# A fused adapter, linear-attention and int8 feed-forward kernel: the last chunk's down product, transposes, maxima and residuals get other banks and engines, and all engines' queues a new order

## The diff under test

In the last chunk alone: the y rows are transposed by PE into the banks of `ps_front` and copied by DVE, where a DMA transposed them (`last_y_transposes`, `last_y_copy`); odd tiles take a second bank for the down product (in `ps_gu`) and for the transposes of the hidden rows (in `ps_front`); maximum, reciprocal, factor and scale are made for each tile, where they were made for two (`last_max`, `last_floor`, `last_recip`, `last_factor`, `last_scale`); the product of the last tile (`last_hidden`), the second low half of x1 (`last_x1_low`) and the four residuals (`last_residual`) move from POOL to DVE. The calls in the queues of all five engines stand in another order, in `start_up`, `step` and `finish`; the number of switches of ACT's tables written in `start_up` falls from 8 to 4 and in `finish` from 9 to 7.

```diff
+        def dn_bank(m, j):
+            return (ps_gu if final(m) and j % 2 == 1 else ps_dn)[:, 0:D]
+        def hT_bank(m, j):
+            return ps_front[:, 0:512] if final(m) and j % 2 == 1 else ps_hT[:]
...
+            def last_y_transposes(n, g):
+                pe.wait_ge(s_yq, TT * n + 2 * g + 2)
+                o = tail_bank(n, ("y01", "y23")[g]).bitcast(F16)
+                for i in range(2):
+                    for k in range(KD):
+                        last = nc.tensor.transpose(o[:, (KD * i + k) * P:(KD * i + k + 1) * P],
+                                                   yq[:, 2 * g + i, k * P:(k + 1) * P].bitcast(F16)[:, 0::2], ident16[:])
+                last.then_inc(yT_ps, 1)
...
+            def last_y_copy(n, b, g):
+                dve.wait_ge(yT_ps, g + 1)
+                dve.wait_ge(gu_ps, TT * (n - 2) + 2 * g + 2)
+                V.tensor_scalar(yqT[b][:, 2 * KD * g:2 * KD * (g + 1), :].rearrange("p t c -> p (t c)"),
+                                tail_bank(n, ("y01", "y23")[g]).bitcast(F16)[:, 0:2 * D], HALF_BIAS, None,
+                                ALU.subtract).then_inc(s_yT, 1)
...
+            def last_x1_low(n, m):
+                dve.wait_ge(s_x1hi, 2 * n + m + 1)
+                V.tensor_tensor(x1T[1][:, m, :], x1f[:, m, :], x1T[0][:, m, :].bitcast(F32),
+                                ALU.subtract).then_inc(s_x1T, 1)
...
+            def last_hidden(m, j):
+                dve.wait_ge(s_sil, m * TT + j + 1)
+                V.tensor_tensor(gu[:, j, F:F2], gu[:, j, F:F2], gu[:, j, 0:F], ALU.mult).then_inc(s_hid_last, 1)
+            def last_max(m, b, j):
...
+                V.tensor_reduce(hmax2[b][:, j, 0:1], gu[:, j, F:F2], AX_X, ALU.max,
+                                apply_absolute_value=True).then_inc(s_hstat, 1)
...
+            def last_residual(m, b, j):
+                i = m * TT + j
+                dve.wait_ge(s_dns, i + 1)
...
+                V.tensor_tensor(fin[j][:], dn_s[j % 2][:], x1k[b][:, j, :], ALU.add).then_inc(s_fin, 1)
```

The end of DVE's queue (m is the last chunk, `NCH - 1`; its arguments cut):

```diff
-                gu_scale(m, 0)
-                gu_scale(m, 1)
-                gu_scale(m, 2)
-                gu_scale(m, 3)
-                down_scale(m - 1, 0)
-                hid_max(m, 0)        # two tiles
-                hid_floor, hid_recip (m, 0)
-                down_scale(m - 1, 1)
-                hid_max(m, 1)        # two tiles
-                down_scale(m - 1, 2)
-                hid_floor, hid_recip (m, 1)
-                down_scale(m - 1, 3)
-                down_scale(m, 0) to (m, 3)
+                last_y_copy(m, 0), (m, 1)
+                down_scale(m - 1, 0)
+                gu_scale(m, 0), (m, 1), (m, 2)
+                down_scale(m - 1, 1)
+                last_max, last_floor, last_recip (m, 0)
+                last_max, last_floor (m, 1)
+                down_scale(m - 1, 2)
+                last_recip(m, 1)
+                gu_scale(m, 3)
+                last_max, last_floor (m, 2)
+                last_hidden(m, 3)
+                last_recip(m, 2)
+                down_scale(m - 1, 3)
+                last_max, last_floor, last_recip (m, 3)
+                down_scale and last_residual of (m, 0) to (m, 3), in turn
```

More of the change, by code:

```diff
@@ L720, in hid_transposes @@
                 pe.wait_ge(s_hq, i + 1)
-                wait(pe, s_hqT, i - PE_ROWS)
-                o = ps_hT[:].bitcast(F16)
+                if not final(m) or j == 0:
+                    wait(pe, s_hqT, i - PE_ROWS)
+                elif j == 1:
+                    pe.wait_ge(s_gu, TT * m + 4)
+                else:
+                    pe.wait_ge(s_hqT, i - PE_ROWS - 1)
+                o = hT_bank(m, j).bitcast(F16)
                 for k in range(FK):
@@ L733, in down @@
                     pe.wait_ge(s_hqT, i - PE_ROWS + 1)
-                wait(pe, s_dns, i)
+                if not final(m) or j == 0:
+                    wait(pe, s_dns, i)
+                elif j == 1:
+                    pe.wait_ge(s_gu, TT * m + 3)
+                else:
+                    pe.wait_ge(s_dns, i - 1)
                 if isinstance(m, int) and m == 0:
@@ L737, in down @@
                 for k in range(FK):
-                    last = mm(ps_dn[:, 0:D], hqT[j % 2][:, k, :], WdT[:, k, :], k == 0, k == FK - 1)
+                    last = mm(dn_bank(m, j), hqT[j % 2][:, k, :], WdT[:, k, :], k == 0, k == FK - 1)
                 last.then_inc(dn_ps, 1)
@@ L843, in step @@
                 c, p = chunks(n, b)
+                x_transposes(c[0], p[0], 0)
+                down(c[3], 0)
                 gate_up(c[2], p[2], 0)
-                down(c[3], 0)
-                x_transposes(c[0], p[0], 0)
                 x_transposes(c[0], p[0], 1)
@@ L909, in finish @@
                 out_job(NCH - 2, 1)
+                gate_up(NCH - 3, 1, 3)
+                down(NCH - 4, 0)
+                qkv_job(NCH - 1, 1, "k1")
+                xa_job(NCH - 2, 0)
                 qkv_job(NCH - 1, 1, "q1")
-                down(NCH - 4, 0)
-                gate_up(NCH - 3, 1, 3)
-                xa_job(NCH - 2, 0)
+                y_job(NCH - 2, 0, 0)
                 down(NCH - 4, 1)
-                y_job(NCH - 2, 0, 0)
+                qkv_job(NCH - 1, 1, "v1")
                 down(NCH - 4, 2)
-                qkv_job(NCH - 1, 1, "v1")
                 y_job(NCH - 2, 0, 1)
@@ L1100, in hid_factor, with last_factor @@
                 nc.scalar.activation(hquant[:, c], hrecip[:, c], ACT.Copy, scale=QMAX).then_inc(s_hquant, 1)
+            def last_factor(m, j):
+                act.wait_ge(s_hstat, 6 * m + 3 * j + 3)
+                act.wait_ge(s_hq, TT * (m - 1) + j + 1)
+                nc.scalar.activation(hquant[:, j:j + 1], hrecip[:, j:j + 1], ACT.Copy, scale=QMAX).then_inc(s_hquant, 1)
             def hid_quantise(m, j):
-                act.wait_ge(s_hquant, 2 * m + j // 2 + 1)
+                act.wait_ge(s_hquant, 2 * m + (j if final(m) else j // 2) + 1)
                 i = m * TT + j
@@ L1306, in finish @@
                 exp_of(NCH - 2, 0, "q1")
+                phi_k(NCH - 2, 1)
+                first_inverse(NCH - 2, 0)
+                hid_whole(NCH - 5, 3)
+                nc.scalar.preload_act_table_set("silu_and_others")
+                silu(NCH - 4, 0, 2)
                 hid_factor(NCH - 4, 0)
                 hid_quantise(NCH - 4, 0)
-                phi_k(NCH - 2, 1)
                 y_quantise(NCH - 3, 1, 0)
@@ L1312, in finish @@
                 x_high(NCH - 1, 1, 1)
+                silu(NCH - 4, 0, 3)
+                nc.scalar.preload_act_table_set("natural_log_exp_and_others")
+                first_inverse(NCH - 2, 1)
+                hid_whole(NCH - 4, 0)
+                y_quantise(NCH - 3, 1, 1)
+                z_high(NCH - 1)
+                x1k_copy(NCH - 3, 1, 0)
                 hid_quantise(NCH - 4, 1)
-                first_inverse(NCH - 2, 0)
-                z_high(NCH - 1)
-                first_inverse(NCH - 2, 1)
@@ L1327, in finish @@
-                x1k_copy(NCH - 3, 1, 1)
+                hid_quantise(NCH - 4, 2)
                 silu(NCH - 3, 1, 1)
-                hid_quantise(NCH - 4, 2)
+                hid_whole(NCH - 4, 1)
+                x1_high(NCH - 2, 0)
+                hid_quantise(NCH - 4, 3)
+                x1_high(NCH - 2, 1)
+                hid_whole(NCH - 4, 2)
+                silu(NCH - 3, 1, 2)
+                silu(NCH - 3, 1, 3)
                 nc.scalar.preload_act_table_set("natural_log_exp_and_others")
+                exp_of(NCH - 1, 1, "k1")
@@ L1331, in finish @@
+                hid_whole(NCH - 4, 3)
+                exp_of(NCH - 1, 1, "q1")
+                phi_k(NCH - 1, 1)
                 first_inverse(NCH - 1, 0)
-                x1_high(NCH - 2, 0)
-                exp_of(NCH - 1, 1, "k1")
-                x1_high(NCH - 2, 1)
-                hid_quantise(NCH - 4, 3)
-                exp_of(NCH - 1, 1, "q1")
-                nc.scalar.preload_act_table_set("silu_and_others")
-                silu(NCH - 3, 1, 2)
-                hid_whole(NCH - 4, 2)
@@ L1479, in start_up @@
                 weight_quantise(7)
+                phi_q(0, 0)
                 weight_quantise(8)
+                product(0, 0, den, ksum)
                 weight_quantise(9)
@@ L1509, in start_up @@
                 x1_low(1, 1)
+                phi_q(2, 1)
+                product(2, 1, den, ksum)
+                hidden(0, 0)
                 hidden(0, 1)
-                phi_q(2, 1)
                 hidden(0, 2)
                 hidden(0, 3)
+                hid_scale(0, 0, 0)
+                product(2, 1, num, kvsum)
                 ratio(2, 0)
-                product(2, 1, den, ksum)
-                product(2, 1, num, kvsum)
-                hid_scale(0, 0, 0)
                 ratio(2, 1)
                 hidden(1, 0)
+                residual(0, 0, 0)
+                phi_q(3, 0)
+                x1_low(2, 0)
+                x1_low(2, 1)
+                hid_scale(0, 0, 1)
```

(108 more changed lines are left out.)

717 lines of the change are left out of this document (350 added, 367 removed).

## What the kernel has to compute

```python
# x: 128 x 32 x 256 f32, that is 4096 rows of 256
def reference(x, ...):
    # adapter 1 (LoRA), then qkv, cumulative linear attention, output product
    x = x + attn(cond(x, W_base, Wt, A, B_w, Wp, scaling, idx1), W_qkv, W_out)
    # adapter 2 (LoRA), then the quantised feed-forward
    return x + ffn(cond2(x, W, A, Bm, scalings, idx2), w_gate_up, w_down)

def attn(x, W_qkv, W_out):
    q, k, v = split(x @ W_qkv.T)            # phi(q), phi(k), phi = elu + 1
    return (q * cumsum(k * v) / (q * cumsum(k) + EPS)) @ W_out.T * HD ** -0.5

def ffn(y, w_gate_up, w_down):              # I = 704
    yq = quant_dequant(y)                   # by row: scale = max|y| / 127, round(y / scale)
    gate, up = split(yq @ quant_dequant(w_gate_up).T)
    h = silu(gate) * up
    return quant_dequant(h) @ quant_dequant(w_down).T
```

## Where the time went without the edit

| what | before |
|---|---|
| median of 3 runs | 313.28 us (312.85 to 315.13) |
| profiled execution, its own time | 313.74 us |
| its span | 311.9 us |
| PE busy | 285.9 us (92%) |
| DVE busy | 252.2 us (81%) |
| ACT busy | 252.8 us (81%) |
| POOL busy | 190.9 us (61%) |
| chain that ended last | PE 68%, DVE 14%, issue 7%, DMA 4% |
| POOL product of a tile, 128x704 | 1710 ns, x32 |
| DVE eviction of gate and up, 128x1408 | 1617 ns, x30 |
| DVE scaling of the down product, 128x256 (timeline) | 0.48 us |

### One profiled run, no edit

How to read it: one execution, slowest core, us unless ns; L and a number is a source line. 1 busy time by engine, 2 the same in 40 slices (tenths; PEclk the granted TensorE clock), 3 DMA queues, 4 the chain that set the end, 5 groups by cost and what they waited for, 6 DMA issues and landing times.

```text
span 311.9 us, 4744 instructions
## 1 busy us (share of the span) xinstructions
PE 285.9 (92%) x1487; PEld 202.1 (65%) x1487; DVE 252.2 (81%) x387; ACT 252.8 (81%) x407; POOL 190.9 (61%) x184
## 2 busy tenths in 40 slices
PE   6999989999998999999998999899999978888774
PEld 3867766687666667765785578666776556457352
DVE  3394898588899989996899699979699899776862
ACT  2545668768979999999989899899789989857882
POOL 1009448744783697269746984846927886775573
PEclk9999999999999999999999999999999999999989
DMA  7953000003022311330251013511003213521212
GB/s 217 353 117 131 0 1 3 0 2 75 27 67 51 102 26 44 68 101 2 51 133 21 34 43 67 129 25 42 2 18 94 60 25 44 135 53 34 68 57 81
DMA packets 44041, 20.31 MB, mean 65 GB/s; under 512 B 31664, under 2 KB 43760, under 8 KB 44016
## 3 DMA queue, kind: packets, MB, share of 16 engines
q1 hardware_dynamic: 43936, 19.94, 25.1%
q10 hardware_dynamic: 80, 0.07, 0.1%
HBM read 8.98 MB, written 4.19 MB: 42 GB/s over the span
## 4 chain that ended last, share of the span: by engine, by line
PE 68%; DVE 14%; issue 7%; DMA 4%; ACT 2%; POOL 2%; POOLq 0%; SPq 0%; DVEq 0%; ACTq 0%
PE ps_front L437 49%; PE ps_gu L437 12%; PE ps_dn L437 3%; DVE shared L1879 2%; DVE hmax L1885 2%; DMA x_in<-in_x_dram 2%; PE ps_front L693 2%; ACT shared L971 2%; DVE shared L1773 1%; DVE shared L1906 1%; DVE ymax L1849 1%; PE ps_front L620 1%; POOL shared L1468 1%; DMA shared<-hw 1%; DMA shared<-yw 1%
## 5 line engine op out<-in xcount | busy, mean ns | idle before, releaser
L1455 POOL TENSOR_TENSOR shared<-shared 128x704 f32<-128x704 f32 x32 | 54.3, 1710 | 14.1 <-ACT shared L1093 13.9
L1879 DVE TENSOR_TENSOR shared<-sw_b,ps_gu 128x1408 f32<-128x1408 f32 x30 | 48.5, 1617 | 5.7 <-PE ps_gu L437 3.8
L437 PE MATMUL ps_gu<-W1T,shared 128*128 128x512 bf16 x180 | 40.6, 361 | 5.0 <-DVE shared L1879 3.8
L437 PE MATMUL ps_front<-xT_hi,Wc_hi 128*128 128x512 f32 x96 | 43.6, 454 | 0.4 <-DVE kphi L1797 0.3
L1468 POOL TENSOR_TENSOR shared<-shared 128x256 f32<-128x256 f32 x32 | 25.4, 797 | 21.4 <-DVE shared L1906 17.2
L437 PE MATMUL ps_front<-xT_hi,Wc_lo 128*128 128x512 f32 x96 | 37.9, 395 | 0.0
L437 PE MATMUL ps_front<-xT_lo,Wc_hi 128*128 128x512 f32 x96 | 37.9, 395 | 0.0
L437 PEld LDWEIGHTS ps_gu<-W1T,shared 128*128 128x128 bf16 x180 | 16.3, 97 | 27.7 <-issue 10.9
L1446 POOL TENSOR_TENSOR attn<-rcp,num 128x512 f32<-128x512 f32 x16 | 22.4, 1402 | 18.2 <-DVE rcp L1830 18.0
L1093 ACT ACTIVATE shared<-shared,ymax 128x704 f32<-128x704 f32 x32 | 28.1, 880 | 5.6 <-DVE shared L1879 5.4
L437 PE MATMUL ps_dn<-WdT,shared 128*128 128x256 bf16 x192 | 27.2, 279 | 5.7 <-DVE shared L1906 5.4
(11 more groups left out here) (204 smaller groups left out, 752.9 us busy)
## 6 DMA issues: line engine op xcount, KB each, us to landing
x_in<-in_x_dram SPq DMA_DIRECT2D x8, 512.0 KB, 4.2
out_dram<-shared SPq DMA_DIRECT2D x32, 128.0 KB, 1.9
shared<-in_L_ffn_w_gate_up_dram SPq DMA_DIRECT2D x1, 1408.0 KB, 8.8
shared<-in_L_attn_W_qkv_dram SPq DMA_DIRECT2D x3, 256.0 KB, 4.8
shared<-in_L_ffn_w_down_dram SPq DMA_DIRECT2D x1, 704.0 KB, 9.9
shared<-hw SPq DMA_TRANSPOSE x24, 2.8
shared<-in_L_cond_Wt_dram SPq DMA_DIRECT2D x1, 256.0 KB, 3.3
shared<-in_L_cond_W_base_dram SPq DMA_DIRECT2D x1, 256.0 KB, 6.5
```

What stands on the lines that cost most here:

```text
L437: return nc.tensor.matmul(o, lhsT, rhs, start=start, stop=stop)
L1455: nc.gpsimd.tensor_tensor(gu[:, j, F:F2], gu[:, j, F:F2], gu[:, j, 0:F], ALU.mult).then_inc(s_hid, 1)
L1879: V.tensor_tensor(gu[:, j, :], sw_b[:], gu_bank(m, j)[:, 0:F2], ALU.mult).then_inc(s_gu, 1)
```

## Timing with the edit

The kernel now needs 0.58% less time.

| what | before | after |
|---|---|---|
| median of 20 runs each, in turns | 314.38 us (312.11 to 315.13) | 311.95 us (310.15 to 316.97) |
| ratio of the changed kernel to before | | 0.9942 (0.992 to 0.9965) |
| profiled execution, its own time | 313.74 us | 313.72 us |
| its span | 311.9 us | 311.9 us |
| DVE busy | 252.2 us | 259.6 us |

What follows compares the result with a forecast made beforehand. PE bounds the middle (33.75 of 35 us busy), an engine-to-engine chain the last 30 us. The end moves from 309.7 to near 306.5, winning 3.2 us, perhaps 4 with ACT's start: 309.7 us predicted, range 306.5 to 314.0.

Steps and rivals of the forecast that it cites:

- the new order of the start and the steps: In the middle stretches, where PE sets the pace: counted as zero, with an uncertainty of some 2 us over the kernel.
- The feared loss of PE in the steps: Start and two repeated steps: DVE or ACT waits in PE's queue, 2 us each, giving 316.5 us; slower by over 1%: 0.10.
- The lighter start of ACT's queue: At the kernel's start: would raise the sum from 3.2 us to perhaps 4 us.
- the chain behind the last eviction: End of the last chunk, last eviction to last residual: about 9 us in place of 14.0.
- the terms named for it: Silu 0.9, product 0.9, maximum 0.8, small steps 0.8, rounding 0.96, transposes 0.5, copy 0.90, down 0.81, scaling 0.48, residual 0.4, handovers 2.
- the gate and up products of the last chunk start 2 us earlier: Last chunk: y's transposes on PE and x1's low half on DVE together start these products 2 us earlier.
- The low half of x1 on DVE: Last chunk: on DVE instead of behind another low half on POOL, it should win some 0.8 us.
- y's way: Last chunk, y's second half: PE transposes and a short DVE copy should need 1.2 us, where DMA took 2.62.
- the last eviction came later still: Last chunk: with two tiles' maxima and two scalings on DVE before it, expected to end at 297 to 298, not 295.76.

## Review

### Why the prediction was right on the direction and wrong on the size

**The main cause.** The kernel became 1.8 us faster (ratio 0.9942, 0.992 to 0.9965) because the chain at the end is shorter. From the last chunk's first product over `A2T` (the xa product) to the last residual, the profile shows 32.42 us before and 29.33 us after. Two pairs of traces split that by clock. With the granted clock fallen near the end (0.68 in the kernel before and 0.62 in the changed kernel with the old order of its start and steps, both from 302 to 306 us) it was 32.42 against 30.29 us. With the clock at 1.00 there (12 idle products put into the kernel before; the changed kernel) it was 31.47 against 29.33. So the chain itself gained 2.1 us at either clock, and the clock about 1 us more where it stayed up. Upstream 0.4 to 0.6 us were given back: in two kernels with the changed kernel's start and steps the xa product starts at 277.73 and 277.90, against 277.31 before. How the 2.1 us divide among the second banks, the maxima by single tiles and the operations moved to DVE is shown only for the banks, below.

**Neutral on the whole, but not in its parts: the new order of the start and the steps.** The forecast counted it as zero. The first x1 addition of chunk 4 (x plus the attention's output) starts at 176.53 us before and at 176.81 with the new order. The changed kernel with the old start and steps took 312.47 us (ratio to before 0.9967, 0.994 to 0.9994), near the changed kernel's 0.9942 and on no account faster. The feared loss of PE in the steps did not come. But steps and end are bound to each other, and the loss comes where one order passes into the other. The xa product starts at 277.31 us with both old, at 277.73 and 277.90 with both new, at 279.10 with old steps and the new end, and at 280.32 with new steps and the old end; that last kernel took 316.67 us (1.0097, 1.0065 to 1.013). The lighter start of ACT's queue, for which the forecast went from 3.2 towards 4 us, gave nothing: the first x1 addition of chunk 0 came at 49.64 us instead of 53.90, but that of chunk 1 at 79.77 instead of 79.87.

**Right: the chain behind the last eviction.** It was put at about 9 us in place of 14.0, though the terms named for it add up to 9.5. It took 8.23 in the profile of the changed kernel with the clock at 1.00, and 9.19 with the clock fallen. At an equal clock 4.8 to 4.9 us were won (13.97 to 9.19, 13.10 to 8.23), for a forecast of 5.0; the clock's share was not foreseen. The second banks are part of it: alone in the kernel before they gave 0.8 us (0.9975, 0.9952 to 0.9998). Taking them out of the changed kernel cost 6.9 us (319.12 us, ratio to before 1.0163), since its order issues two transposes in a row and PE then waited 3.01 us. The banks and the order belong together.

**Wrong: the step that failed is "the gate and up products of the last chunk start 2 us earlier".** They did not start earlier. The first eviction came 11.76 us after the xa product, against 11.91 before. The 2 us had two parts, and both were spent by the order of the queues:

- The low half of x1 on DVE was to win 0.8 us. It won 0.7 us from the second x1 addition on (274.40 to 277.31 before, 278.16 to 280.38 after). But DVE's new order puts a maximum of 1.61 us between the two additions, which start 2.58 us apart instead of 1.31. From the first addition to the xa product it is 4.80 us instead of 4.22.
- y's way was to cost 1.2 us instead of 2.62. For the second half it does: rounding ends at 290.16, its copy at 291.37. But the first eviction hangs on the first half. DVE takes the maximum of y's first half behind one of chunk 6, for which it waits 1.73 us for POOL and then works 1.62, so it comes 0.56 us later than before. The copy of the first half is done at 289.89; PE's queue has the transposes of the second half ahead of the first gate and up product, which starts at 290.75. The new way is still worth having: with the DMA put back into the changed kernel, the first eviction came 0.95 us later and the kernel took 313.27 us (ratio 0.9997, 0.9966 to 1.0027), some 1.7 us more; traces of like clock show 1.1 us more (31.38 against 30.29). It saved a loss inside the new order, not 2 us against the old one.

The Trainium skill, VectorE: DVE Perf Modes, section "The three transpose paths", gives a 128x128 bf16 transpose 390 ns on TensorE and 1309 ns by DMA. The direction agrees here: four 128x128 transposes took 0.39 us on PE with 0.42 us for the copy, and the DMA of the same rows 2.62 us.

**What followed: the last eviction came later still.** It was expected to end at 297 to 298 us instead of 295.76, and ended 21.10 us behind the xa product instead of 18.45. On the kernel before's time axis, with the 0.4 to 0.6 us from upstream, that is near 299. The work put in between was not the miss. The forecast left 3.2 to 4.2 us for it (the 2 us, and 1.2 to 2.2 on top); from the start of the first eviction to the end of the last it grew by 2.8 (6.54 to 9.34 us). Two queues hold the last eviction. DVE makes two scalings, two tiles' maxima and their small steps between the third and the last eviction, 296.91 to 299.88. And in PE's queue the last gate and up product stands behind a down product of chunk 6, which waited 1.21 us for DVE's scaling; it runs from 298.11 to 299.46, so DVE alone could have been only 0.4 us sooner. DVE then works with hardly a gap until 306.7, where before it idled between the last scalings; until the last tile's reciprocal at 304.96 us the way of the last chunk goes through DVE's queue, and behind that from ACT to PE and back. That the evictions in another order would be faster was not tried.

**The sum.** Forecast: 5.0 us won behind the last eviction, 1.2 to 2.2 lost before it, net about 3.2, and up to 4 with ACT's start. Measured in the profiled pair: 5.7 won, 2.65 lost, net 3.1, of which 1 us is the clock; less some 0.5 upstream. That leaves 1.6 us at an equal clock and 2.6 with the clock's share, and 1.8 (1.1 to 2.5) was measured. How often the clock stays up at the end was not resolved: 13 of the 20 runs of the changed kernel show 1.000 over the whole run, and none of the 48 runs of the kernel before in the later comparisons does. Nor was it resolved how often a start is disturbed, as the mean clock of a run does not tell a fall at its start from one at its end.

### What to carry to other kernels

When work is taken off a slow path, follow the queue of each engine to the next consumer: a faster way for data wins nothing if the instruction that uses it stands behind other work in an in-order queue. A second bank was worth little in an order that takes turns (0.8 us), and the order that issues in pairs was ruinous without it (6.9 us), so try the two together. The orders of steps and end belong together too: the new steps with the old end cost 3 us, though each order did well with its own. Compare the ends of two traces from a common event, and pair traces of the same granted clock, since one disturbed start of 2.5 us hid the whole gain between two profiles of equal length.

### What the runs showed of the hardware

- PE's clock fell though PE had no long idle time. In the kernel before PE's longest waits from 294 to 302 us are 1.22 and 1.42 us and PE is busy 4.55 of 8 us; then the granted clock is 0.68 from 302 to 306, and six down products take up to 1.44 instead of 0.81 us. Of the two levels, 1.2 and 2.4 GHz, this stretch has both: 0.50 from 302 to 304, 1.00 from 305. With one bank in the changed kernel it is 0.50, the lower level throughout, for 8 us.
- With 12 idle products put into the kernel before, PE was busy 7.17 of those 8 us, and the clock was 1.00 up to 308. The Trainium skill, TensorE: Matmul & The Clock Gate, Part 1, says that "the default state is throttled, and activity releases the throttle"; this pair of traces agrees. The busy time of those 8 us does not tell the outcome by itself: the changed kernel had 5.11 us and kept 1.00, and the kernel before with the new start and steps had 5.13 and fell to 0.70.
- The fall costs about 1 us of the chain here (30.29 against 29.33 us, with the same 21.10 us up to the last eviction in both).
- One execution of the changed kernel had a granted clock of 0.79 from 8 to 16 us (0.50 from 9 to 11), after PE had begun on x at 8.70 us instead of 7.55 and 7.06. Its first x1 addition came at 52.22 instead of 49.64 and 49.69 us. It did not recover those 2.5 us.
- For 704 f32 elements per partition DVE took 0.89 us for the product that POOL makes in 1.71, and for the residual of 256 elements 0.42 instead of 0.72.
